# Row lists from products of 0/1 matrices on TensorE in place of scatters to memory, in an attention and mixture-of-experts kernel

## The edit

The 64 scatters, the list in memory, its first fill, its load and the transpose are gone. For each of 64 columns of 128 token and expert pairs, VectorE makes a 0/1 matrix of the lane within a block (`in_blocks`, six columns in one operation) and GpSimd two 128 x 71 pieces of the block, one times the column's number, one times the row number (`blocks_of`). TensorE multiplies them, six columns in one accumulation of 142 columns ahead of a beat (`list_rows`, 11 of them in beats 19 to 32), VectorE adds up the results (`add_found`), and beat 33 makes the row lists (`slot_tokens`). SyncE's stores of row tiles 16 to 31 move from beats 0 to 7 to beats 12 to 19, behind the transposing loads. The last group of norms moves from beats 4 to 7 to beats 7 and 8; the routing is spread (choose from beat 3, count 8, places 9 to 14 in six parts in place of three, split 15 and 16, tile weights 40 to 43). Two staging buffers of the expert weights change places. In the diff, renamed semaphores, constants and the cuts inside `places` are left out.

```diff
...
-            return 0 if h == HALF - 1 else h % 3
+            return 1 if h == HALF - 1 else (1, 0, 2)[h % 3]
         def raw_uses(h):
...
-        slot_rows = stats[:, :, :].rearrange("p i s -> p (i s)")[0:HALVES, 0:P]
+        PICKS = 6
+        CHUNKS = -(-2 * NT // PICKS)
+        in_block = [routing[:, 384 * u:384 * (u + 1)].bitcast(BF16).rearrange("p (q n) -> p q n", q=PICKS)
+                    for u in range(2)]
+        split = routing[:, 768:1024].rearrange("p (a q) -> p a q", a=4)
+        block_f, block_i, lane_i, lane_f = (split[:, a, :] for a in range(4))
+        wide = PICKS * HALVES
+        of_block = [routing[:, 1024 + wide * u:1024 + wide * (u + 1)].bitcast(BF16)
+                    .rearrange("p (q n) -> p q n", q=PICKS) for u in range(2)]
+        assert 1024 + 2 * wide <= 2048
+        found = work[:, 4256:4256 + 2 * HALVES]
+        no_row = work[:, 4256 + 2 * HALVES:4256 + 3 * HALVES]
...
-        TURN = BANKS * SH1 - 3
-        CHOOSE, COUNT, PLACES, SPLIT, TILES = 2, 7, 8, 11, 14
+        NORMS, STORES = 7, 12
+        CHOOSE, COUNT, PLACES, SPLIT, TILES = 3, 8, 9, 15, 40
+        LIST0 = SPLIT + 4
         assert not any(k % 4 == 3 for k in beat_banks(COUNT))
+        LIST = [n for n in range(LIST0, BANKS * SH1) if not any(k % 4 == 3 for k in beat_banks(n - 1))][:CHUNKS]
+        MADE = [n - 2 for n in LIST]
+        LISTED = LIST[-1] + 1
+        def picks(c):
+            return range(PICKS * c, min(PICKS * (c + 1), 2 * NT))
         SETUP = 12
         GATE_STEP = SETUP + 1
...
-            sp.wait_ge(sm["empty_ready"], 1)
-            sp.dma_start(slot_dram.rearrange("(j p) a -> j (p a)", p=P), empty).then_inc(sm["empty_st"], 16)
             for i in range(NT + 1):
...
                 if g == 0 and 2 <= tau + 1 < SH1:
                     next_rows(tau + 1)
-                for z in range(stored, min(stored + 2, NT)):
-                    store_rows(z)
-                stored = min(stored + 2, NT)
-            sp.wait_ge(sm["scat"], 16 * 2 * NT)
-            sp.dma_start(slot_rows, slot_dram.rearrange("(j p) a -> j (p a)", p=P)).then_inc(sm["slot_in"], 16)
+                if n >= STORES:
+                    for z in range(stored, min(stored + 2, NT)):
+                        store_rows(z)
+                    stored = min(stored + 2, NT)
             for tau in range(SH1, SH1 + ROUTED + 2):
                 next_rows(tau)
...
-            def scatter(q):
-                k, i = divmod(q, NT)
-                pool.indirect_dma_start(slot_dram, bass.IndirectOffsetOnAxis(slot_u[:, k, i:i + 1], 0),
-                                        tokf[:, k, i:i + 1], None).then_inc(sm["scat"], 16)
             done = NT + 1 - LAG
-            scattered = 0
-            for n_ in range(BANKS * SH1):
-                if done < NT:
-                    for z in range(done, min(done + 2, NT)):
-                        second_norm(z)
-                    done = min(done + 2, NT)
-                if n_ >= SPLIT:
-                    if n_ == SPLIT:
-                        pool.wait_ge(sm["empty_st"], 16)
-                        pool.wait_ge(sm["places_ready"], 1)
-                    for q in range(scattered, min(scattered + 2, 2 * NT)):
-                        scatter(q)
-                    scattered = min(scattered + 2, 2 * NT)
-            for q in range(scattered, 2 * NT):
-                scatter(q)
+            for z in range(done, NT):
+                second_norm(z)
+            def blocks_of(c):
+                if c >= 2:
+                    pool.wait_ge(sm["list_ps"], c - 1)
+                for t, q in enumerate(picks(c)):
+                    pool.tensor_scalar(of_block[c % 2][:, t, 0:HALVES], iot[:, :], block_f[:, q:q + 1], float(q + 1),
+                                       ALU.is_equal, ALU.mult)
+                    last = pool.tensor_scalar(of_block[c % 2][:, t, HALVES:2 * HALVES], iot[:, :],
+                                              block_f[:, q:q + 1], row_no[:, :], ALU.is_equal, ALU.mult)
+                last.then_inc(sm["of_block_ready"], 1)
+            pool.wait_ge(sm["const_ready"], CONSTANTS)
+            pool.wait_ge(sm["places_ready"], 1)
+            pool.iota(no_row, pattern=[[P, HALVES]], base=ROWS + P, channel_multiplier=1,
+                      allow_small_or_imprecise_dtypes=True).then_inc(sm["no_row_ready"], 1)
+            for c in range(CHUNKS):
+                blocks_of(c)
...
+            summed, listed = [0], [0]
             def sum_squares(h):
+                summed[0] = h + 1
                 pe.wait_ge(sm["norm_ready"], h + 1)
                 if h > 0:
                     pe.wait_ge(sm["scale_ready"], h)
+                if listed[0]:
+                    pe.wait_ge(sm["list_read"], listed[0])
                 if h == sums_by(COUNT + 1):
                     pe.wait_ge(sm["count_read"], 1)
                 pe.matmul(pRoute[:, 0:1], ones_b[:, :], norm_b[:, h % 2:h % 2 + 1], start=True, stop=True)\
...
-            def turn_slots():
-                pe.wait_ge(sm["slot_in"], 16)
-                pe.wait_ge(sm["scale_ready"], HALF)
-                pe.transpose(pRoute[:, 0:HALVES], slot_rows, identf[0:HALVES, 0:HALVES]).then_inc(sm["slot_ps"], 1)
+            def list_rows(c):
+                pe.wait_ge(sm["in_block_ready"], c + 1)
+                pe.wait_ge(sm["of_block_ready"], c + 1)
+                pe.wait_ge(sm["scale_ready"], summed[0])
+                if c > 0:
+                    pe.wait_ge(sm["list_read"], c)
+                last_pick = len(picks(c)) - 1
+                for t in range(last_pick + 1):
+                    last = pe.matmul(pRoute[:, 0:2 * HALVES], in_block[c % 2][:, t, :], of_block[c % 2][:, t, :],
+                                     start=(t == 0), stop=(t == last_pick))
+                last.then_inc(sm["list_ps"], 1)
+                listed[0] = c + 1
             def before_beat(n):
...
                     pe.wait_ge(sm["lg_done"], NT)
+                if n in LIST:
+                    list_rows(LIST.index(n))
             def after_beat(n):
...
                     weight_banks(beat_banks(n))
-                if n == TURN:
-                    turn_slots()
             old = None
...
                     act.wait_ge(sm["places_ready"], 1)
+                if t == NSL and m == 1 and h == 0:
+                    act.wait_ge(sm["tok_ready"], 1)
                 at = m * SLOT // 2 + h * 1024
                 junk = wts[:, t, at:at + 1024].bitcast(BF16)
                 act.activation(junk, raw_half(half)[:, h * 1024:(h + 1) * 1024], ACT.Square,
...
-                if 4 <= n < 8:
-                    for q in range(3 * (n - 4), min(3 * (n - 4) + 3, 11)):
+                if NORMS <= n < NORMS + 2:
+                    for q in range(6 * (n - NORMS), min(6 * (n - NORMS) + 6, 11)):
                         newton(LAST_GROUP, q)
             ONE2 = float(254 << 23)
...
                 if k == 1:
-                    dve.tensor_copy(slot_u[:, :, :], posf).then_inc(sm["places_ready"], 1)
+                    flat = posf.rearrange("p k i -> p (k i)")
+                    link(dve.tensor_copy(block_f.bitcast(I32), flat))
+                    link(dve.tensor_scalar(block_i.bitcast(I32), block_f.bitcast(I32), P.bit_length() - 1, None,
+                                           ALU.logical_shift_right))
+                    link(dve.tensor_scalar(lane_i.bitcast(I32), block_f.bitcast(I32), P - 1, None, ALU.bitwise_and))
+                    link(dve.tensor_copy(lane_f, lane_i.bitcast(I32)))
+                    dve.tensor_copy(block_f, block_i.bitcast(I32)).then_inc(sm["places_ready"], 1)
+            def in_blocks(c):
+                if c == 0:
+                    dve.wait_ge(sm["const_ready"], CONSTANTS)
+                    dve.wait_ge(sm["places_ready"], 1)
+                if c >= 2:
+                    dve.wait_ge(sm["list_ps"], c - 1)
+                qs = picks(c)
+                shape = [P, len(qs), P]
+                dve.tensor_tensor(in_block[c % 2][:, 0:len(qs), :],
+                                  lane[:, :].rearrange("p (a n) -> p a n", a=1).to_broadcast(shape),
+                                  lane_f[:, qs[0]:qs[-1] + 1].rearrange("p (q a) -> p q a", a=1).to_broadcast(shape),
+                                  ALU.is_equal).then_inc(sm["in_block_ready"], 1)
+            def add_found(c):
+                dve.wait_ge(sm["list_ps"], c + 1)
+                if c == 0:
+                    dve.tensor_copy(found, pRoute[:, 0:2 * HALVES]).then_inc(sm["list_read"], 1)
+                    return
+                dve.wait_ge(sm["list_read"], c)
+                dve.tensor_tensor(found, found, pRoute[:, 0:2 * HALVES], ALU.add).then_inc(sm["list_read"], 1)
             def routed_tiles(t):
                 return t.rearrange("p (j a) -> p j a", a=1).to_broadcast([P, HALVES, E])
...
-                dve.wait_ge(sm["slot_ps"], 1)
-                link(dve.tensor_copy(yrow[:, :], pRoute[:, 0:HALVES]))
```

(53 more changed lines are left out.)

## The program it belongs to

```
x = x + xattn(ctx, ctx, layernorm(x))        # x: 4 x 1024 x 256, ctx: 4 x 154 x 256
z = layernorm(x)                             # 4096 tokens of 256
shared   = silu(z @ sw1.T) @ sw2.T           # hidden 1024
logits   = z @ gate_w.T                      # 8 experts
g, idx   = top_k(logits, 2); g = softmax(g)
selected = sum over the 2 chosen e of g_e * (silu(z @ ew1[e].T) @ ew2[e].T)
out = x + shared + selected
```

## Baseline

| | before |
|---|---|
| median of 3 runs | 758.48 us (755.6 to 762.01) |
| profiled execution | 760.77 us, span 759.0 us |
| granted TensorE clock, mean | 0.977 |
| TensorE (PE) busy | 696.8 us, 92% |
| ScalarE (ACT) busy | 436.6 us, 58% |
| VectorE (DVE) busy | 377.6 us, 50% |
| GpSimd (POOL) busy | 270.6 us, 36% |

### One profiled run, no edit

The page is one execution under the profiler, slowest core; times in us unless marked ns, Lnnn a source line. Parts: engine busy times, 40 slices in busy tenths (PEclk is TensorE's granted clock), DMA queues, the critical chain, the costliest instruction groups (busy, mean ns, idle before and its releaser), DMA issues.

```text
span 759.0 us, 17283 instructions
## 1 busy us (share of the span) xinstructions
PE 696.8 (92%) x5993; PEld 609.9 (80%) x5993; DVE 377.6 (50%) x866; ACT 436.6 (58%) x774; POOL 270.6 (36%) x318
## 2 busy tenths in 40 slices
PE   5988989885998979799999999999999999999987
PEld 4877767774898968588888888888888888878865
DVE  3457888787764544343333333333333333323597
ACT  2158888874787855175555555555555555545532
POOL 1000156725572764323334443334433344321000
PEclk9899999998999989899999999999999999999998
DMA  9602346324569360213322222223223323221795
GB/s 277 203 1 70 105 118 181 112 78 131 73 86 134 63 82 2 72 41 72 78 77 78 78 73 75 78 72 85 77 73 76 82 73 80 75 57 36 190 335 197
DMA packets 100687, 74.89 MB, mean 99 GB/s; under 512 B 62657, under 2 KB 93376, under 8 KB 100608
## 3 DMA queue, kind: packets, MB, share of 16 engines
q1 hardware_dynamic: 82288, 39.40, 23.0%
q0 software_dynamic: 8864, 18.66, 8.4%
q10 hardware_dynamic: 9456, 15.73, 8.1%
HBM read 42.49 MB, written 17.76 MB: 79 GB/s over the span
## 4 chain that ended last, share of the span: by engine, by line
PE 58%; issue 14%; POOL 14%; DVE 7%; ACT 3%; DMA 2%; SPq 0%; ACTq 0%; POOLq 0%; DVEq 0%
PE bank L780 27%; PE bank L796 27%; POOL slot_rows L514 8%; DVE xres L1444 3%; POOL wts L498 3%; POOL wts L503 2%; PE bank L637 1%; DVE work L1487 1%; ACT wts L980 1%; DMA wts<-in_L_xattn_Wo_dram 1%; POOL wts L505 1%; PE bank L625 1%; DVE work L1183 1%; DMA stats<-slot_rows 1%; DMA slot_rows<-tokf,slot_u 0%
## 5 line engine op out<-in xcount | busy, mean ns | idle before, releaser
L780 PE MATMUL bank<-work,wts 128*128 128x256 f16 (+1 forms) x2640 | 315.9, 269 | 11.8 <-DMA work<-ln_rows 8.8
L796 PE MATMUL bank<-wts,work 128*128 (+1 forms) x2472 | 308.4, 275 | 11.6 <-DVE xres L1456 9.2
L780 PEld LDWEIGHTS bank<-work,wts 128*128 (+1 forms) x2640 | 249.9, 99 | 45.6 <-DMA work<-ln_rows 9.3
L1039 ACT ACTIVATE work<-bank,tab 128x512 f32<-128x512 f32 (+1 forms) x220 | 143.7, 659 | 239.6 <-PE bank L780 233.4
L796 PEld LDWEIGHTS bank<-wts,work 128*128 128x128 f16 x2472 | 242.3, 99 | 44.4 <-issue 11.4
L1487 DVE SCALAR_TENSOR_TENSOR work<-work,tab 128x512 f16<-128x512 f32 x192 | 144.2, 751 | 220.3 <-ACT work L1044 219.4
L548 POOL DMA_INDIRECT expert_rows<-stage,yrow x71 | 77.5, 1091 | 227.3 <-DVE stage L1472 183.2
L1044 ACT ACTIVATE work<-work,tab 128x512 f16<-128x512 f32 (+1 forms) x220 | 151.6, 694 | 6.8
L514 POOL DMA_INDIRECT slot_rows<-tokf,slot_u x64 | 65.8, 1028 | 53.5 <-issue 40.5
L541 POOL DMA_INDIRECT stage<-ln_rows,tok x71 | 69.5, 979 | 32.0 <-issue 21.0
L1174 DVE SCALAR_TENSOR_TENSOR wts<-bank,wscale,wts 128x512 f16<-128x512 f32 x72 | 53.5, 748 | 22.9 <-ACT wts L980 22.8
(11 more groups left out here) (207 smaller groups left out, 468.7 us busy)
## 6 DMA issues: line engine op xcount, KB each, us to landing
stage<-in_L_ffn_experts_w_dram ACTq DMA_DIRECT2D x6, 1024.0 KB, 8.4
rout<-in_L_ffn_experts_w_dram ACTq DMA_DIRECT2D x5, 1024.0 KB, 5.5
xres<-in_x_dram SPq DMA_DIRECT2D x4, 1024.0 KB, 9.8
wts<-in_L_ffn_experts_w_dram ACTq DMA_DIRECT2D x4, 1024.0 KB, 5.6
ln_rows<-wts SPq DMA_DIRECT2D x32, 128.0 KB, 1.8
rout<-expert_rows SPq DMA_DIRECT2D x16, 256.0 KB, 4.6
stage<-expert_rows SPq DMA_DIRECT2D x16, 256.0 KB, 5.1
out_dram<-xres SPq DMA_DIRECT2D x16, 256.0 KB, 4.7
```

Of the source, the lines that this page charges most:

```text
L780: last = pe.matmul(pH[g][:, r * R + at:r * R + at + w], w1_part(part, sw, k, c * P, P), xT[tau % 2][:, sx, k, at:at + w], start=first, sto ...
L796: last = pe.matmul(pY[:, h * D:(h + 1) * D], hring[:, g, sh, r * R + h * P:r * R + (h + 1) * P], w2_part(off[h] if isinstance(off, tuple) ...
L1039: halves(tau, lambda o_, i_, q, c: act.activation(o_, i_, ACT.Silu, scale=tab[:, q, c:c + 1]), sring[:, g % 2, :], pH[g][:, :], 0).then_in ...
```

## A guess before measuring

TensorE was taken to bound the kernel, with only its early gaps to win: 758 us - 22 (three gaps) + 5 (products) + 4 (late first blocks) + 1 (VectorE), rounded to 745 us, between 733 and 757.

## Measured

New time over old: 1.0341, so slower.

The changed kernel takes 782.40 us (median of 4 runs, 779.51 to 783.11), the kernel before 757.04 us over all runs of that comparison: ratio 1.0341, 95% interval 1.0301 to 1.0381. It is slower by 3.4%. Every ratio here is taken over the fast runs of both kernels alone, so it differs a little from the quotient of the medians beside it.

What follows compares the result with a forecast made beforehand.

Steps and rivals of the forecast that it cites:

- The hole ahead of beat 12: TensorE between 170 and 190 us: 8.6 us idle at a lowered clock; moving transposes ahead of SyncE's stores saves about 10 us.
- The end of the list and the scatters' share of the DMA engines: At 308 us, list ready by beat 33 saves about 8 us; between 280 and 290, no scatters on DMA saves 4.
- The products on TensorE: 64 added products of 142 columns, at most 0.105 us each: under 7 us, taken as 5 us lost.
- GpSimd's pieces: 128 pieces of 71 columns, scaled from 0.627 us for 256: about 0.25 us each, 3 us for six, a beat's pace.
- What that does to TensorE: At beat 19, GpSimd's first 0/1 blocks come about 4 us late, as it must first finish norms of rows 20 to 31.
- The price for narrow pieces near 0.627 us: Rival: GpSimd's 128 pieces last 80 us where 45 are at hand; TensorE waits 35, about 776 us; slower had 0.09.
- VectorE's part: VectorE gets about 1.3 us more work in eleven beats, costing 1 us.

## Afterwards

### Why the prediction was wrong

The prediction was 745 us (733 to 757), faster; the kernel takes 782.40 us. The main cause: GpSimd makes the 128 narrow 0/1 pieces of the list in 87 us (202.87 to 289.62), and TensorE, which now multiplies them in beats 19 to 32 in program order, stood 36.8 us ahead of the products, and ran the beats behind the gaps partly at the lower clock level. With the pieces made by VectorE in wide operations and all else of the change kept, the kernel took 747.02 us, 0.9805 of the kernel before (0.972 to 0.989), where the change as it is takes 1.0341: the pieces as they were made cost about 5%. Most of that comes with their narrowness: with GpSimd still making them, but in four operations of 426 columns in place of twelve of 71, the kernel took 0.9895 of the time before (0.9818 to 0.9972).

- **The hole ahead of beat 12** (stores of row tiles ahead of the transposing loads in SyncE's queue; forecast 10 us): right in size, and the cause only in part. From beat 0 to beat 12 the change took 41.68 us in place of 53.60, 11.9 less. The stores' move alone, in the kernel before, gave 6.0 of them; all else of the change without it gave nothing (54.40 us, with 12.2 us of waiting for rows). Both were needed; the rows below this list show why.
- **The end of the list and the scatters' share of the DMA engines** (forecast 8 + 4 us): the direction was right and the size too small. From beat 33 to the end the kernel took 486.75 us in place of 503.16, 16.4 us less: about 9.8 us around beat 46, where TensorE had waited for the list, and 7.2 us around beat 40. The gap ahead of beat 40 is in both traces with scatters (8.6 and 8.5 us from beat 39 to 40) and in none of the four without (3.1 us); that the scatters' use of the DMA engines made it is not shown, and these engines were busy for only 0.25 of the time between 280 and 290 us.
- **The products on TensorE** (forecast 5 us, under 7 at most): near. Six take 0.54 us at the full clock; 64 took 7.1 us busy with those at the lower level.
- **GpSimd's pieces** (forecast 0.25 us each, 3 us for six columns of pairs, "just the pace of a beat"): this step failed. It scaled a 0.627 us operation of 256 columns down to 71 columns, as if most of the cost went with the columns; in proportion it would be 0.17 us, and for the 0.25 no working is given. The pieces take 0.54 and 0.62 us undisturbed, 0.60 and 0.70 us in the mean: 7.1 to 9.1 us for six columns of pairs, 8.2 in the mean, where a beat takes 3.06 us and eleven of the fourteen beats from 19 to 32 want a portion. In operations of 426 columns the same compare and multiply took 1.74 us, six times the columns for less than three times the time, so a part of each narrow piece does not go with the columns: about 0.4 us by 71 against 426 columns, 0.2 us by the wide compare at 284 columns (0.93 us) and 426 (1.29 us), both estimates. The other reason is that this compare and multiply costs more by the column than the norm's operation (0.55 us undisturbed for 256 columns); the types of the operands differ as well.
- **What that does to TensorE** (forecast 4 us at the first product): the first wait alone was 11.5 us. GpSimd was free of the late norms only at 202.7 us, 7 us after the places were ready (195.45), and then took 7.3 us for the first six columns, not 3. So up to 7 of the 36.8 us are owed to the late norms; no run has the norms early and the places early as well. The price for narrow pieces near 0.627 us had been put at 35 us of waiting and 776 us in all, while slower had a chance of only 0.09; 36.8 us came. That the two are so near is partly luck: the pieces took 87 us in place of the 80 of that sum, and began late. The sum had nothing for the clock: a beat's first twelve matmuls took 2.77 us in four of the beats behind a gap and 2.60 us in a fifth, 1.47 us otherwise, and with the second twelve of these beats (1.67 to 2.13 us) that is about 8.8 us (an estimate from these lengths).
- **VectorE's part** (forecast 1 us): not to be seen while GpSimd is the late one. With the pieces on VectorE it was busy 9.64 of 10 us in places, and TensorE waited 12.1 us for it.

What filled the hole ahead of beat 12 in the kernel before (start, length, operation, and in brackets TensorE's idle time and what ended it):

```profile
173.24 1.47 PE L796 MATMUL bank<-wts,work 128*128 128x256 f16 x12 [1.81 <-DVE xres L1456]
...
178.23 0.18 PE L740 MATMUL bank<-norm_b,ones_b 128*128 128x1 bf16 x1 [3.08 <-DVE norm_b L1142]
...
186.90 1.93 PE L780 MATMUL bank<-work,wts 128*128 128x256 f16 x12 [3.68 <-DMA work<-ln_rows]
```

Only 3.68 us of the 8.6 us idle were waiting for rows; 4.9 us were waiting for VectorE, which ran the routing then. Each wait covered a part of the other: with the routing spread and the stores in their old place, the wait for rows was 12.2 us in one piece. So the stores' move and the spread routing had to come together.

The old list was no quicker to make: 64 scatters and the gaps between them filled 195.44 to 301.7 us. But TensorE needed that list only at beat 46, with 32 beats of other work from the first scatter (in beat 14) to there, and waited 5.8 us for it. The new list needs TensorE at 11 places from beat 19 on, so the same slow engine holds up eight of them, and the 15 beats behind beat 32 come too late to cover anything. That the time before was bound in this stage by the list as well is shown by the run that moved the stores alone: beat 12 came 7.9 us earlier, TensorE waited 18.4 us for the list, and the ratio was 1.0001 (0.9952 to 1.0051).

### What to carry to other kernels

Price an operation by a row of the same operation at nearly the same width; scaling a wide row down to a narrow one leaves out the part that does not shrink, and many narrow operations pay that part many times. Before work is taken from an engine that runs ahead and put between the steps of the bounding engine, compare the helper's time for one portion (8.2 us) with the step it must keep up with (3.06 us). A gap that is closed early in a stage is worth nothing (here a ratio of 1.0001 with the stores alone moved) when the stage ends with a wait for another engine's list: see which wait ends last.

### What the runs showed of the hardware

Some of GpSimd's narrow pieces are also stretched while VectorE works on the same memory. From the timelines of the changed kernel:

```profile
228.89 0.62 POOL L539 TENSOR_SCALAR wts<-iot,wts,row_no 128x71 bf16<-128x71 f32 x1
...
234.27 1.39 POOL L539 TENSOR_SCALAR wts<-iot,wts,row_no 128x71 bf16<-128x71 f32 x1
234.37 0.97 DVE L1409 TENSOR_TENSOR wts<-lane,wts 128x768 bf16<-128x768 f32 x1
```

The same operation takes 0.62 us alone (VectorE is idle from 228.17 to 232.35) and 1.39 us where VectorE compares two operands in SBUF at that time; it ends 0.32 us after VectorE's. The Trainium skill, "SBUF — State Buffer", section "Who interferes with whom", has the rule that a VectorE instruction with two SBUF inputs contends with a GpSimd instruction that reads SBUF; the trace agrees, with 1.39 beside 0.62 us. All 21 of the 128 pieces that took at least 0.1 us longer than the median ran beside a VectorE operation with two inputs, but others beside one kept their 0.54 or 0.62 us; what decides is not shown. Over all pieces it is about 9 us of 83 (an estimate): 595 and 703 ns in the mean beside medians of 541 and 619.

The spacing tells something else than the lengths: from 226.24 to 227.57, start to start, two pieces take 1.33 us, their lengths 0.54 + 0.62 = 1.16; from 246.17 to 247.28 the same two take 1.11 us, less than their lengths. The Trainium skill, "Perfetto Trace Analysis", section "GPSIMD Engine Instruction", advises to time such instructions by the spacing of their starts; in the first of these two places that is 15% more than the lengths.
